# Flamingo-style block on one core: batch 0 of the first mixture routed among the first attention's tiles, its normalisation moved ahead, routing steps from a batch's first units

## The diff under test

In stage 0, the normalisation, input transpose, logits and routing of mixture batch 0 are placed at tiles 5 to 14. The normalisations of mixture batches 1 and 2 are done at tiles 8 to 15, that of batch 3 right after the last update of stage 0 and before the first `mult`. Each of the four batches has rows of its own in `xn`. In the mixture, the units no longer hold `moments` and `scale_rows`; `xt_in` and `logits` of the next batch stand at PE's units 0 and 1, routing on DVE at units 3 to 13 in smaller parts, and the output of the batch before (`out_back`, `update`) moves from units 0 and 3 to 5 and 8, except in the last batch. The third mixture keeps its places. The norms (0, 2) and (0, 3) of stage 0 move from tiles 2 and 6 to 2 and 3.

```diff
-        X_ORDER = [n for n in NORMS if n[0] != 4]
+        X_ORDER = [(0, 0), (0, 1), (0, 2), (1, 0), (0, 3)] + [n for n in NORMS[5:] if n[0] != 4]
...
+        def xn_place(s, b):
+            return b if s == 1 else b % 2
...
-        NORM_AT, OUT_AT, XN_AT, ADD_AT, XHI_AT, XLO_AT, SCORE_AT = 0, 2, 3, 3, 5, 6, 8
-
-        ROUTE_AT = [(8, 9, 10, 11, 12, 13, 13), (16, 16, 16, 17, 18, 19, 20), (8, 8, 8, 9, 10, 11, 12), (8, 8, 8, 9, 10, 11, 12)]
-        COUNT_AT = 10
-        WEIGH_AT = [14, 21, 14, 13]
-        COMBT_AT = [16, 24, 16, 15]
-        PE_BACK, PE_XN, PE_LOGITS, PE_RUN = 0, 2, 5, 11
-        PE_COMB = [13, 21, 13, 12]
+        NORM_AT, OUT_AT, XN_AT, TAIL_XT_AT, PE_TAIL_XT = 0, 2, 3, 5, 2
+        XHI_AT, XLO_AT, SCORE_AT = {0: 3, 2: 5}, {0: 3, 2: 6}, {0: 4, 2: 8}
+
+        ROUTE_AT = {0: (5, 6, 7, 9, 10, 11, 11, 12, 12), 2: (8, 8, 8, 8, 8, 9, 10, 11, 12)}
+        WEIGH_AT = {0: 13, 2: 14}
+        COMBT_AT = {0: 15, 2: 16}
+        PE_XN, PE_LOGITS, PE_RUN, PE_COMB = {0: 0, 2: 2}, {0: 1, 2: 5}, 11, {0: 12, 2: 13}
+
+        def pe_back(l, b):
+            return 5 if l == 0 and b < B - 1 else 0
+
+        def add_at(l, b):
+            return 8 if l == 0 and b < B - 1 else 3
```

ACT and PE get the tiles 7 and 9 for their parts of batch 0 (before: 12 and 14 on ACT, 12 and 13 on PE). This is DVE's loop of stage 0:

```diff
                         if i < 15:
                             max0(i + 1)
+                        if stages > 1:
+                            if i == 7:
+                                lo_x(0, 0)
+                            if i == 9:
+                                route_scores(0, 0)
                         if i < NQ0:
                             weights0(i)
-                        if stages > 1 and i == 13:
-                            lo_x(0, 0)
                         probs0_out(i)
                         if i >= 1:
                             update0(i - 1)
-                        if i % 4 == 2 and i < 8:
-                            norm(0, i // 4 + 2)
+                        if i in (2, 3):
+                            norm(0, i)
                         if stages > 1:
+                            if i == 5:
+                                moments(1, 0)
+                            if i == 6:
+                                scale_rows(1, 0)
+                            if i == 8:
+                                moments(1, 1)
                             if i == 9:
-                                moments(1, 0)
+                                scale_rows(1, 1)
                             if i == 10:
-                                scale_rows(1, 0)
-                            if i == 14:
-                                route_scores(0, 0)
                                 route_pairs(0, 0)
-                            if i == 15:
+                                route_rounds(0, 0)
+                            if i == 11:
                                 route_groups(0, 0)
+                            if i == 12:
+                                route_masks(0, 0)
                                 route_top(0, 0)
+                            if i == 13:
                                 route_mark(0, 0)
                                 route_chosen(0, 0)
+                                route_weigh(0, 0)
+                            if i == 14:
+                                route_end(0, 0)
+                                moments(1, 2)
+                            if i == 15:
+                                scale_rows(1, 2)
                     update0(15)
                     if stages > 1:
-                        route_weigh(0, 0)
-                        route_end(0, 0)
+                        norm(1, 3)
```

More of the change, by code:

```diff
@@ L465, in xn_row @@
                 return wk[:, 5 - b, 128 * k:128 * k + 128]
-            return freq[b % 2][:, k, :] if s == 4 else xn[:, TB * (b % 2) + k, :]
+            return freq[b % 2][:, k, :] if s == 4 else xn[:, TB * xn_place(s, b) + k, :]
+        def xn_place(s, b):
+            return b if s == 1 else b % 2
         def wait_low(eng, k):
@@ L800, in _ @@
                     if s == 0:
-                        rsqrt(1, 0)
+                        for b in range(B):
+                            rsqrt(1, b)
                     continue
@@ L807, in _ @@
                             chain(b * NC[2] + c)
-                        if b + 1 < B and c == NORM_AT:
+                        if l == 2 and b + 1 < B and c == NORM_AT:
                             rsqrt(s, b + 1)
@@ L1085, in _ @@
                             weights0(i)
+                        if stages > 1:
+                            if i == 7:
+                                pre_x(0, 0)
+                            if i == 9:
+                                pre_score(0, 0)
                         if i < 15:
@@ L1093, in _ @@
                                 project_out(i // 4 + 1, i % 4 - 1)
-                        if stages > 1:
-                            if i == 12:
-                                pre_x(0, 0)
-                            if i == 14:
-                                pre_score(0, 0)
                 elif s in (4, 6):
@@ L1142, in _ @@
                             if b + 1 < B:
-                                if c == XHI_AT:
+                                if c == XHI_AT[l]:
                                     pre_x(l, b + 1)
-                                if c == SCORE_AT:
+                                if c == SCORE_AT[l]:
                                     pre_score(l, b + 1)
@@ L1148, in _ @@
                                     pre_comb(l, b + 1)
-                            elif s == 1 and c == XHI_AT:
+                            elif s == 1 and c == TAIL_XT_AT:
                                 xf(s + 1, 0)
@@ L1737, in _ @@
                             scores0(i + 1)
+                        if stages > 1:
+                            if i == 7:
+                                xt_in(1, 0)
+                            if i == 9:
+                                logits(0, 0)
                         transpose0(i)
@@ L1745, in _ @@
                                 project(i // 4 + 1, i % 4 - 1)
[L1746 to L1750, removed]
                     values0(15)
@@ L1819, in _ @@
                             down(l, b, c)
-                            if c == PE_BACK and b >= 1:
+                            if b >= 1 and c == pe_back(l, b):
                                 out_back(l, b - 1)
@@ L1824, in _ @@
                             if b + 1 < B:
-                                for at, p in ((PE_XN, 0), (PE_LOGITS, 1), (PE_RUN, 2), (PE_COMB[l], 3)):
+                                for at, p in ((PE_XN[l], 0), (PE_LOGITS[l], 1), (PE_RUN, 2), (PE_COMB[l], 3)):
                                     if c == at:
                                         pre(b + 1, p)
-                            elif s == 1 and c == PE_XN:
+                            elif s == 1 and c == PE_TAIL_XT:
                                 xt_in(s + 1, 0)
@@ L1866, in scale_rows @@
                 dve.wait_ge(q["rstd_set"], norm_num(s, b))
-                before = [n for n in X_ORDER[:X_ORDER.index((s, b))] if n[1] % 2 == b % 2][-1:] if s != 4 else []
+                before = [n for n in X_ORDER[:X_ORDER.index((s, b))] if xn_place(*n) == xn_place(s, b)][-1:] if s != 4 else []
                 if before:
@@ L2094, in route_pairs, with route_rounds @@
                     link(dve.tensor_tensor(u[:, :, :, 4:8], v[:, :, :, 0:4], v[:, :, :, 4:8], ALU.min))
+            def route_rounds(l, b):
+                if l == 0:
+                    u = tour[:, :, :].rearrange("p (k g) j -> p k g j", k=TB)
                     for first, second, n, o in ((0, 4, 2, 8), (8, 10, 1, 12)):
@@ L2103, in route_groups @@
             def route_groups(l, b):
-                c_ = ch[:, :, 0:N_EXP[l]]
                 if l == 0:
-                    v = ch[:, :, 0:32].rearrange("p k (g j) -> p k g j", g=4)
                     u = tour[:, :, :].rearrange("p (k g) j -> p k g j", k=TB)
@@ L2113, in route_groups, with route_masks @@
                     link(dve.memset(t8[:, :, 2:8], LOW))
+            def route_masks(l, b):
+                c_ = ch[:, :, 0:N_EXP[l]]
+                if l == 0:
+                    v = ch[:, :, 0:32].rearrange("p k (g j) -> p k g j", g=4)
                     for t in range(TB):
@@ L2519, in _ @@
                             mult(l, b, c)
-                            if c == ADD_AT and b >= 1:
+                            if b >= 1 and c == add_at(l, b):
                                 dve.wait_ge(q["outt_ps"], fnum(l, b - 1))
@@ L2525, in _ @@
                             if b + 1 < B:
-                                if c == NORM_AT:
+                                if l == 2 and c == NORM_AT:
                                     moments(s, b + 1)
-                                if c == XN_AT:
+                                if l == 2 and c == XN_AT:
                                     scale_rows(s, b + 1)
-                                if c == XLO_AT:
```

(4 more changed lines are left out.)

## What the kernel has to compute

```python
# stage 0: layer norm, low-rank-adapted projections, attention over 32 context keys and S own keys, x += tanh(g) * attn
# stage 1: layer norm, then this mixture, x += tanh(g) * ffn
def _gate(x, gate_w, gate_bias):                 # 32 experts
    logits = jnp.einsum('th,eh->te', x, gate_w)
    scores = jax.nn.sigmoid(logits)
    scores_choice = scores + gate_bias[None, :]
    grp = scores_choice.reshape(T, N_GROUP, E // N_GROUP)      # 4 groups of 8
    top2, _ = jax.lax.top_k(grp, 2)
    group_scores = top2.sum(-1)
    _, grp_idx = jax.lax.top_k(group_scores, TOPK_GROUP)       # 2 groups
    ...
    masked = jnp.where(expert_mask > 0, scores_choice, 0.0)
    _, topk_idx = jax.lax.top_k(masked, TOP_K)                 # 8 experts
    topk_w = jnp.take_along_axis(scores, topk_idx, axis=1)
    topk_w = topk_w / (topk_w.sum(-1, keepdims=True) + 1e-20) * ROUTED_SCALING
def _mlp(x, wg, wu, wd):
    return silu(x @ wg.T) * (x @ wu.T) @ wd.T
```

## Where the time went without the edit

| what | us |
|---|---|
| median of 3 runs | 895.05 |
| lowest, highest | 890.86, 896.4 |
| span of the profiled execution | 888.9 |
| PE busy | 757.4 (85%) |
| DVE busy | 558.4 (63%) |
| ACT busy | 373.4 (42%) |
| POOL (GpSimd) busy | 390.4 (44%) |

### Its profile

The page is one execution under the profiler, slowest core; times in us unless marked ns, Lnnn a source line. Parts: engine busy times, 40 slices in busy tenths (PEclk is TensorE's granted clock), DMA queues, the critical chain, the costliest instruction groups (busy, mean ns, idle before and its releaser), DMA issues.

```text
span 888.9 us, 14103 instructions
## 1 busy us (share of the span) xinstructions
PE 757.4 (85%) x3936; PEld 538.1 (61%) x3936; DVE 558.4 (63%) x1813; ACT 373.4 (42%) x832; POOL 390.4 (44%) x381
## 2 busy tenths in 40 slices
PE   6999879999989876785899687999989887988885
PEld 3477756666767554554889686565655453655553
DVE  3378677878788375755433575978778644524554
ACT  0244234444444434532446334546456555213331
POOL 2000034545456443354564343655356663245661
PEclk8799979999999978976799899999999999899998
DMA  5022999800000311003776751000320000022325
GB/s 142 1 72 86 340 331 333 262 1 1 0 1 1 84 29 25 18 25 98 226 208 188 203 166 35 26 1 1 107 74 10 13 13 13 17 55 79 90 52 142
DMA packets 74396, 79.36 MB, mean 89 GB/s; under 512 B 17769, under 2 KB 61424, under 8 KB 74194
## 3 DMA queue, kind: packets, MB, share of 16 engines
q1 hardware_dynamic: 68112, 69.49, 27.0%
q0 software_dynamic: 5024, 8.54, 2.9%
q10 hardware_dynamic: 1186, 0.43, 0.2%
HBM read 40.48 MB, written 39.85 MB: 90 GB/s over the span
## 4 chain that ended last, share of the span: by engine, by line
PE 54%; DVE 21%; issue 10%; POOL 6%; ACT 4%; DMA 3%; SPq 1%; ACTq 0%; POOLq 0%; DVEq 0%
PE psum L1169 49%; POOL y L745 3%; DVE hb L2304 2%; DVE hb L2305 1%; POOL s L740 1%; DVE hb L2302 1%; DVE mr L1969 1%; PE psum L1688 1%; PE psum L1228 1%; DMA chosen<-in_mask_1x1xSxS_ik 1%; PE psum L1356 1%; DVE x L1942 1%; DVE const L1925 1%; DMA l_hi<-y 1%; DMA s<-l_hi,l_lo 1%
## 5 line engine op out<-in xcount | busy, mean ns | idle before, releaser
L677 POOL TENSOR_TENSOR h_lo<-hb,h_hi 128x512 fp32r<-128x512 f32 x68 | 87.8, 1293 | 121.4 <-ACT h_hi L905 121.3
L1169 PE MATMUL psum<-xt_hi,wa_hi 128*128 128x512 f32 x272 | 127.7, 470 | 13.0 <-DVE hb L2305 8.2
L745 POOL DMA_INDIRECT y<-xn x93 | 92.1, 990 | 82.8 <-DVE xn L2061 41.7
L887 ACT ACTIVATE hb<-psum 128x512 f32<-128x512 f32 x136 | 81.0, 596 | 81.7 <-PE psum L1169 81.6
L1169 PE MATMUL psum<-xt_lo,wa_hi 128*128 128x512 f32 x272 | 107.6, 396 | 0.0
L672 POOL TENSOR_TENSOR hb<-hb,wsb 128x512 f32<-128x512 f32 x64 | 82.6, 1291 | 53.3 <-DVE hb L2302 46.2
L1169 PEld LDWEIGHTS psum<-xt_hi,wa_hi 128*128 128x128 f32 x272 | 52.2, 192 | 35.7 <-DVE hb L2305 13.9
L1169 PE MATMUL psum<-hb,wa_hi 128*128 128x512 f32 x136 | 70.0, 595 | 0.5 <-POOLq L674 0.5
L2302 DVE TENSOR_TENSOR hb<-hb,psum 128x512 f32<-128x512 f32 x68 | 46.0, 685 | 37.7 <-ACT hb L887 27.8
L1169 PE MATMUL psum<-l_lo,l_hi 128*128 (+1 forms) x204 | 57.1, 380 | 10.8 <-issue 5.7
L648 POOL TENSOR_TENSOR rstd<-veps,neghalf 128x4 f32<-128x4 f32 x20 | 20.3, 1016 | 97.1 <-DVE veps L1863 96.3
(11 more groups left out here) (352 smaller groups left out, 1708.1 us busy)
## 6 DMA issues: line engine op xcount, KB each, us to landing
s<-l_lo SPq DMA_DIRECT2D x20, 1386.0 KB, 16.7
l_hi<-in_pack SPq DMA_DIRECT2D x24, 322.0 KB, 3.4
l_lo<-in_pack SPq DMA_DIRECT2D x22, 322.0 KB, 3.5
xn<-s SPq DMA_DIRECT2D x93, 66.0 KB
stage<-in_pack SPq DMA_DIRECT2D x13, 256.0 KB, 2.6
y_in<-y SPq DMA_DIRECT2D x8, 256.0 KB, 3.8
l_hi<-y SPq DMA_DIRECT2D x8, 256.0 KB, 4.8
stage<-in_L_ffn_W SPq DMA_DIRECT2D x12, 128.0 KB, 2.4
```

The lines of the kernel that those rows point to most:

```text
L677: pool.tensor_tensor(h_lo[:, k % 3, :], hb[:, k % 4, :], h_hi[:, k % 3, :].bitcast(F32), ALU.subtract).then_inc(q["hlo_pool"], 1)
L745: pool.indirect_dma_start(y3, bass.IndirectOffsetOnAxis(xe3[:, j % XE, 128:129].bitcast(I32), 0), xe3[:, j % XE, 0:128], None, bounds_chec ...
L887: act.activation(hb[:, k % 4, :], G[k % 2][:, :], ACT.Silu).then_inc(q["sg_done"], 1)
L1169: return pe.matmul(o, l, r, start=start, stop=stop, skip_group_check=True)
```

## Measured

Run time went down by 0.83%.

Over 20 runs each, the changed kernel takes 887.40 us (881.45 to 900.55) and the kernel before 893.86 us (889.15 to 901.17). The ratio is 0.9917, with a 95% interval from 0.9892 to 0.9943: about 7.4 us less. It leaves out two runs of the changed kernel (897.93 and 900.55 us) that fell in a slow state with a lower clock; the medians of all runs are 6.5 us apart. The profiled executions span 888.9 us before and 883.3 us after.

A forecast was written before the change was run, and what follows sets the result against it. PE was taken to wait for DVE's routing at the hand-over and, inside the mixture, where routing makes DVE the limit. Gains of 6 + 6 = 12 us off 895 gave 883 us, range 875 to 892.

The forecast's parts named there:

- 6 at the hand-over from the attention to the mixture: Between attention and first mixture: first multiply near 115 instead of 120.77 us, a gain of 6 us.
- 6 inside the mixture: First mixture: 6 us of PE idleness regained over three batches, with DVE and PE about balanced.
- 11.1 us of routing: At the hand-over: batch 0's routing on DVE, from 105.77 to 116.88 us, leaves this place.
- the tiles stretch by 3 to 4: Late attention tiles: taking in routing and normalisations lengthens them by 3 to 4 us.
- some 15 us of work met 8 us of idle time: Seven or so late tiles, about 30 us: DVE offers some 8 us; routing and normalisations ask about 15.
- the exposed half of a normalisation: Before the first multiply: batch 3's normalisation takes about 4 us; PE filling its banks hides about half.
- PE need not restart at the lower clock: At the hand-over: PE avoids restarting at the lower clock, which helps the 6 us gain; no separate size.
- 6 of 10 us of PE idleness: Inside the mixture: three batches with 3.3 us of PE idleness each, 10 us, of which 6 come back.
- a DVE with less to do: In the mixture: each of three batches loses a normalisation from DVE; part of the 6 us there.
- a wider spread: In the mixture: routing spreads over more units, about balancing DVE and PE; part of the 6 us there.
- The rival: Attention tiles and mixture: ten tiles lose 1 us each, logits stall 1 us per batch; about 896 us; slower had 0.07.
- nothing downstream gives the gain back: After the changed stretch: DMA queues are quiet after the first third, so no gain should be lost.

## Afterwards

### Why the prediction held in its range, and was wrong in where the time comes from

The main cause of the measured 0.9917: in the first mixture DVE's routing steps for the next batch stand at earlier units and in smaller parts, so that PE waits less for the multiplies that DVE does between them. A batch is 17 units, each with two such multiplies. Batches 1 and 2 fell from 46.43 and 46.44 to 44.75 and 44.78 us, and PE's wait for the multiplies in batch 2 from 2.5 to 1.7 us; its waits for the weights behind them fell by another 0.4, and its busy time by 0.4. With those steps and the weights' transposes behind them alone put back late, and all else of the change kept, the batches took 46.40 and 46.43 us again, PE waited 2.5 us, and the mixture took 181.68 us: 182.44 before, 176.56 with the whole change. So these places give 5.1 of the 5.9 us. The rest is in batch 0 of the mixture. With the normalisations out of the mixture and all its other places of before, that batch was 0.9 us shorter than before, and batches 1 and 2 no shorter at all.

- **Forecast: 12 us off, 6 at the hand-over from the attention to the mixture and 6 inside the mixture; 883 us, with a chance of 0.70 for more than 1% faster.** Measured were 7.4 us, 0.8%, which falls among the outcomes within 1% that had a chance of 0.23. In the traces the hand-over gave 0.0 us and the mixture 5.9. So the sum came true by one of its two halves, and the time lies in the range of 875 to 892 us because the range was wide enough for that.

- **Forecast: the hand-over gains 6 us, since 11.1 us of routing leave it and the tiles stretch by 3 to 4. Wrong; this is the step that failed.** From the first row maximum to the first Silu the kernel took 78.96 us before and 78.95 after; the first multiply even came 0.9 us later (81.11 us for 80.25). Both terms were mis-sized.

  The tiles stretched by 5.63 us (61.59 to 67.22). By the prediction's own figures some 15 us of work met 8 us of idle time, which leaves 7; it put down 3 to 4 without a reason. And of the 5.63 us only part is that work. The largest piece is one that the prediction put at nothing: the attention's own last normalisation moved from tile 6 to tile 3, right behind another. The step from the fifth to the sixth maximum took 6.47 us instead of 3.34: DVE did the normalisation ahead of the maximum, and PE waited 2.55 us. At tile 6 no wait of PE had gone with it. By the seventh tile PE is 2.8 us later than before, counted from the first maximum. The four input transposes of batch 0 add 0.5 us, which makes 3.2 us by the tenth maximum, before DVE has begun with the routing. The last 2.4 us came with the routing's parts: 28.61 us for 26.20 from the tenth to the sixteenth maximum, with PE idle 2.65 us for 0.78. The normalisation at tile 3 was never put back alone, so what the change would be worth without its move is open.

  The tail behind the last maximum shrank by only 5.64 us (17.37 to 11.73), where 9 had been counted: 11.1 of routing less some 2 for the exposed half of a normalisation. With the other three normalisations left in the mixture and only batch 0 routed early, the tail took 8.53 us at the full clock. So taking the routing out gives some 8.8 us there and not 11.1. With the normalisations ahead as well, the tail took 10.87 to 11.73 us in four kernels, 2.3 to 3.2 more. Two things are different there. The statistics of batch 2 stand on DVE ahead of an update of `x`, and PE waits 2.21 us for it instead of 0.98. And behind that wait the granted clock falls to 0.50, as it did in the tail before. The prediction had hoped that PE need not restart at the lower clock; the mean clock of the tail was 0.70 before and 0.65 after. How the 2.3 to 3.2 us divide between the wait and the clock was not measured. The normalisation of batch 3 took 3.7 us (4 were forecast), and the first multiply begins only with its end, at 117.37 us, 2.2 us behind the first Silu; before the change it was 1.3.

  The early routing itself did its work: with the normalisations ahead and the routing of batch 0 put back late the first Silu came at 85.67 us, so it is worth some 6 us to a kernel that has the normalisations ahead.

- **Forecast: the mixture gives back 6 of 10 us of PE idleness. Right: first Silu to last update went from 182.44 to 176.56 us, 5.9 less.** Of it 1.7 us each are in batches 1 and 2, and 2.9 in batch 0, of which 0.9 came also with all places of before (44.96 us for 45.84); batch 3, which has no batch to route for, is 0.3 longer.

- **Forecast: that comes from a DVE with less to do and from a wider spread. Only the second half carries.** With the normalisations out of the mixture and all places of before, DVE's work in a batch fell from 39.00 to 34.96 us, and the batch took 46.44 us: nothing gained. That DVE was busy 7.62 of 8 us while PE was idle 1.5 was read rightly, but that window lies at units 12 to 15 of a batch. The work taken off stood at units 0 and 3, and PE's waits were the same with and without it. The load isn't free either at the new places: with 3.8 us of it put back there a batch took 45.50 us, 0.7 more.

- **The rival: PE's logits at unit 1 wait for a low part that DVE makes at unit 3, and a step between a maximum and a copy delays each tile.** Its first half didn't come: the longest step between two Silus that goes with the logits is 4.12 us after, 4.11 before. It does come once DVE has more to do: with 3.8 us of work put back it was 4.86 us. The second half didn't come as told. Only at tiles 7 and 9 does a routing step stand between a maximum and its copy. But DVE is filled up in the last tiles: between the fifteenth and the sixteenth maximum it is busy without a pause and PE only 2.75 of 4.55 us. The cost is the 2.4 us above for six tiles, not 1 us for each of ten.

- **Forecast: nothing downstream gives the gain back.** No transfer is seen to do it. But behind the mixture the profiled execution after the change took 4.6 us more than the one before (591.5 and 587.0 us, mean granted clock 0.92 and 0.93), and ahead of the first maximum 4.3 us less (0.91 and 0.79). TensorE's work is the same in both stretches, and both differences go with its clock, below. The 20 runs average over that; their 7.4 us (5.1 to 9.7) hold the 5.9 us that the stretch of the change shows.

### What to carry to other kernels

When work is taken off a busy engine, ask at which step another engine waits for it: 4 us of VectorE work taken from where nobody waited gave nothing, and moving routing steps up to three units earlier gave 1.7 us a batch. Work hidden inside a stage that is already nearly full comes back as a longer stage; count both sides, and count what is moved into the gap that was to be closed. A step moved along the way, here one normalisation from tile 6 to tile 3, needs a price too: in the trace it cost 2.8 us. And where single executions differ by more than the change, measure between two events of one trace, not between totals.

### What the runs showed of the hardware that was not expected

The granted clock of TensorE differed in the same stretch of the same code. Ahead of the first row maximum, from 24 to 30 us, it was 0.50, the 1.2 GHz level, in the profiled execution before, and 1.00, 2.4 GHz, in the one after:

```profile
24.00:30.00 6.00, 6.00 (x22) 1.89 (x22) 0.39 (x1) 0.00 (x0) 0.72 (x6) 0.50 0.01 3
```

```profile
24.00:30.00 6.00, 5.50 (x28) 2.27 (x28) 3.14 (x10) 0.60 (x1) 0.48 (x5) 1.00 0.01 3
```

The two first maxima are 4.3 us apart, and here is where most of it arises: the small matmuls of this stretch take 0.63 us a pair before and 0.40 after. Likewise, after the same gap in PE's work in stage 0 (busy 3.4 of 6 us), the clock stayed at 1.00 in two of six kernels with this gap and fell to 0.72 to 0.73 over the next 6 us in the four others. The first fifteen steps between maxima took 67.2 us in the two kernels with the early routing whose clock stayed, and 68.8 to 68.9 in three whose clock fell. Behind the mixture, the time to the end was between 587 and 594 us over the seven kernels, with the same work there. The Trainium skill, TensorE: Matmul & The Clock Gate, Part 1, says that the monitor's window runs freely and does not begin with the kernel, so that the point of the transition varies from run to run. These traces agree: the same gap was followed by either level. An idle gap of PE thus costs more than itself in some executions. The spread of one kernel's runs, 881 to 901 us, goes with the clock too: in the nine shortest of the changed kernel's 20 its mean was 0.934 to 0.940, in the seven longest 0.920 to 0.929. How much of the spread comes from such gaps was not measured.
